# Transposes of the attention weights: singly between matmuls, or four together behind a tile

**Profiler page.** One profiled execution on the slowest core, in us unless ns is written; L12 is line 12 of the kernel. 1 busy time (PEld: TensorE's weight loads), 2 busy tenths in 40 slices (PEclk: granted clock), 3 DMA queues, 4 the chain that ended last, 5 costly groups with the idle time before them and its releaser, 6 DMA issues. The chain is left out here.

```text
span 2542.6 us, 49034 instructions
## 1 busy us (share of the span) xinstructions
PE 2350.1 (92%) x20413; PEld 1875.4 (74%) x20416; DVE 945.0 (37%) x2345; ACT 938.9 (37%) x1743; POOL 726.6 (29%) x498
## 2 busy tenths in 40 slices
PE   4569999999999999999999999999997589779999
PEld 2258888888888888888788787878885259667887
DVE  7713333333333333333333333333332573354121
ACT  1125252534425253443535244352524312334140
POOL 5423232323223232223233232322321021014140
PEclk9789999999999999999999999999998775589999
DMA  4331010101101010110101011010100300024130
GB/s 176 100 99 49 18 43 30 39 22 40 42 27 43 30 40 22 39 40 30 43 28 38 25 39 39 30 43 18 43 18 6 155 1 1 0 62 129 62 98 19
DMA packets 53501, 116.19 MB, mean 46 GB/s; under 512 B 29312, under 2 KB 30208, under 8 KB 51104
## 3 DMA queue, kind: packets, MB, share of 16 engines
q1 hardware_dynamic: 50976, 108.85, 13.2%
q10 hardware_dynamic: 2304, 4.20, 0.5%
HBM read 100.41 MB, written 12.62 MB: 44 GB/s over the span
## 5 line engine op out<-in xcount | busy, mean ns | idle before, releaser
L792 PE MATMUL b_kv<-b_hi,w_hi 128*128 128x366 f32 (+2 forms) x1280 | 431.0, 337 | 20.6 <-POOL b_lo L518 20.6
L568 ACT ACTIVATE b_kT<-b_kv,b_kb 128x366 f32<-128x366 f32 (+2 forms) x320 | 169.6, 530 | 716.0 <-PE b_kv L794 715.6
L793 PE MATMUL b_kv<-b_lo,w_hi 128*128 128x366 f32 (+2 forms) x1280 | 399.9, 312 | 0.0
L794 PE MATMUL b_kv<-b_hi,w_lo 128*128 128x366 f32 (+2 forms) x1280 | 397.4, 310 | 0.0
L667 DVE COPY b_V<-b_kv 122x512 f32<-122x512 f32 (+2 forms) x208 | 143.9, 692 | 610.0 <-PE b_kv L813 610.0
L698 DVE CUSTOM_DVE_ANT_0 b_S<-b_s,b_rb 128x366 f32<-128x366 f32 (+2 forms) x640 | 276.1, 488 | 239.6 <-PE b_s L851 239.4
L811 PE MATMUL b_kv<-w_hi,b_hi 128*122 128x512 f32 (+2 forms) x832 | 353.2, 425 | 0.0
L812 PE MATMUL b_kv<-w_lo,b_hi 128*122 128x512 f32 (+2 forms) x832 | 327.9, 394 | 0.0
L813 PE MATMUL b_kv<-w_hi,b_lo 128*122 128x512 f32 (+2 forms) x832 | 327.9, 394 | 0.0
L792 PEld LDWEIGHTS b_kv<-b_hi,w_hi 128*128 128x128 f32 x1280 | 241.5, 189 | 81.7 <-issue 62.5
L874 PE MATMUL b_t<-b_ident,b_S 128*123 128x128 f32 (+1 forms) x1664 | 261.1, 280 | 18.6 <-ACT b_pt L603 14.0
(11 more groups left out here) (185 smaller groups left out, 3206.5 us busy)
## 6 DMA issues: line engine op xcount, KB each, us to landing
b_raw<-in_ctx_txt SPq DMA_DIRECT2D x48, 732.0 KB, 4.2
f_wraw<-in_w_up_gate SPq DMA_DIRECT2D x32, 512.0 KB, 3.6
b_raw<-in_ctx_img SPq DMA_DIRECT2D x16, 516.0 KB, 3.5
b_raw<-in_ctx_txt SPq DMA_DIRECT2D x16, 512.0 KB, 3.4
a_wd<-in_w_down SPq DMA_DIRECT2D x1, 4096.0 KB, 18.4
q_spill<-a_qs SPq DMA_DIRECT2D x16, 256.0 KB, 5.7
wd_spill<-a_wd SPq DMA_DIRECT2D x4, 1024.0 KB, 5.9
b_q<-q_spill SPq DMA_DIRECT2D x16, 256.0 KB, 3.3
```

Source lines behind the costliest of these rows:

```text
L568: nc.scalar.activation(kT[:, oc, 0:n], k_ps[:, 0:n], ACT.Identity, bias=bias).then_inc(k_done, 1)
L792: pe.matmul(out, w_hi[:, w, c, o], h[:, c, :], start=c == 0, stop=False)
L793: pe.matmul(out, w_hi[:, w, c, o], l[:, c, :], start=False, stop=False)
L794: last = pe.matmul(out, w_lo[:, w, c, o], h[:, c, :], start=False, stop=c == C - 1)
```

**Old kernel.**

| | before |
|---|---|
| median of three runs, us | 2549.82 (2542.17 to 2549.96) |
| profiled execution: its time, its span, us | 2544.44, 2542.6 |
| mean granted TensorE clock | 0.943 |
| TensorE matmuls busy, us | 2350.1 (92%) |
| TensorE weight loads busy, us | 1875.4 (74%) |
| VectorE, ScalarE, GpSimd busy, us | 945.0, 938.9, 726.6 |
| the transposes (L874): count, busy us, mean ns | 1664, 261.1, 280 |
| idle of TensorE just before them, us | 18.6, of it 14.0 for ScalarE's copy (L603) |

**Computes.**

```python
ctx_img, ctx_txt = context[:, :257], context[:, 257:]
q = rms_norm(linear(x, q_w, q_b), norm_q_w).reshape(B, L, NH, HD)
k = rms_norm(linear(ctx_txt, k_w, k_b), norm_k_w).reshape(B, -1, NH, HD)
v = linear(ctx_txt, v_w, v_b).reshape(B, -1, NH, HD)
k_img = rms_norm(linear(ctx_img, k_img_w, k_img_b), norm_k_img_w).reshape(B, -1, NH, HD)
v_img = linear(ctx_img, v_img_w, v_img_b).reshape(B, -1, NH, HD)
out = (attention(q, k, v) + attention(q, k_img, v_img)).reshape(B, L, 512)
return linear(out, o_w, o_b)
```

**Patch.** Each group's transposes, from the second group on, are issued one at a time after the 5th, 7th, 9th and 11th of the twelve matmuls of a key or value tile. The wait for the buffer comes with the first of them. The group's number and the tile that it belongs to are the same; the sixteen matmuls of group n stay behind the tile. The first group of a batch, and those of the last batch, keep their four transposes together.

```diff
+BETWEEN = (5, 7, 9, 11)
-                def keys(b, bb, u, slot, oc):
+                def keys(b, bb, u, slot, oc, turning=None):
...
+                    k = 0
                     for c in range(C):
-                        pe.matmul(out, w_hi[:, w, c, o], h[:, c, :], start=c == 0, stop=False)
-                        pe.matmul(out, w_hi[:, w, c, o], l[:, c, :], start=False, stop=False)
-                        last = pe.matmul(out, w_lo[:, w, c, o], h[:, c, :], start=False, stop=c == C - 1)
+                        for weight, data in ((w_hi, h), (w_hi, l), (w_lo, h)):
+                            last = pe.matmul(out, weight[:, w, c, o], data[:, c, :], start=k == 0, stop=k == 3 * C - 1)
+                            k += 1
+                            if turning is not None and k in BETWEEN:
+                                turn(*turning, BETWEEN.index(k))
                     last.then_inc(k_mm, 1)
...
-                def turn(b, n):
+                def turn(b, n, i):
...
-                    if n:
-                        copied(pe, b, n - 1)
-                    else:
-                        copied(pe, b - 1, NG - 1)
-                    if t < SHARED:
-                        pe.wait_ge(etxt_done, NP * b + 4 * r + 4)
-                    elif (t, r) == (SHARED, 0):
-                        pe.wait_ge(pimg_done, b + 1)
-                    for i in range(4):
-                        last = pe.transpose(t_ps[0:m, i * P:(i + 1) * P], S[:, 4 * r + i, col:col + m], ident[:])
-                    last.then_inc(pt_mm, 1)
+                    if i == 0:
+                        if n:
+                            copied(pe, b, n - 1)
+                        else:
+                            copied(pe, b - 1, NG - 1)
+                        if t < SHARED:
+                            pe.wait_ge(etxt_done, NP * b + 4 * r + 4)
+                        elif (t, r) == (SHARED, 0):
+                            pe.wait_ge(pimg_done, b + 1)
+                    ins = pe.transpose(t_ps[0:m, i * P:(i + 1) * P], S[:, 4 * r + i, col:col + m], ident[:])
+                    if i == 3:
+                        ins.then_inc(pt_mm, 1)
...
                         for oc in range(C):
-                            keys(b, bb, u, slot, oc)
+                            keys(b, bb, u, slot, oc, turning=inside(b - 1, u, oc))
                             if oc == 1:
                                 previous(b, bb, u, 1)
-                            if not first:
-                                behind(b - 1, 1 - bb, u, oc)
+                            if b and u == 0 and oc == 0:
+                                for i in range(4):
+                                    turn(b - 1, 0, i)
+                            if place(b - 1, u, oc) is not None:
+                                weigh(b - 1, 1 - bb, place(b - 1, u, oc))
```

More of the change, by code:

```diff
@@ L790, in keys, with values @@
                     o = slice(oc * P, (oc + 1) * P)
+                    k = 0
                     for c in range(C):
-                        pe.matmul(out, w_hi[:, w, c, o], h[:, c, :], start=c == 0, stop=False)
-                        pe.matmul(out, w_hi[:, w, c, o], l[:, c, :], start=False, stop=False)
-                        last = pe.matmul(out, w_lo[:, w, c, o], h[:, c, :], start=False, stop=c == C - 1)
+                        for weight, data in ((w_hi, h), (w_hi, l), (w_lo, h)):
[3 more added lines that the diff above has]
+                                turn(*turning, BETWEEN.index(k))
                     last.then_inc(k_mm, 1)
-                def values(b, bb, u, slot, t, midway=None):
+                def values(b, bb, u, slot, t, midway=None, turning=None):
                     g = UNITS * b + u
@@ L809, in values @@
                     k = slice(at, at + m)
+                    n = 0
                     for c in range(C):
-                        pe.matmul(out, h[:, c, k], w_hi[:, w, c, :], start=c == 0, stop=False)
-                        pe.matmul(out, h[:, c, k], w_lo[:, w, c, :], start=False, stop=False)
-                        last = pe.matmul(out, l[:, c, k], w_hi[:, w, c, :], start=False, stop=c == C - 1)
+                        for data, weight in ((h, w_hi), (h, w_lo), (l, w_hi)):
+                            last = pe.matmul(out, data[:, c, k], weight[:, w, c, :], start=n == 0, stop=n == 3 * C - 1)
+                            n += 1
+                            if turning is not None and n in BETWEEN:
+                                turn(*turning, BETWEEN.index(n))
                         if midway is not None and c == 1:
@@ L894, in weigh @@
                     last.then_inc(pv_mm, 1)
[L896 to L899, removed]
                 def spread(b):
@@ L908, in spread, with place @@
                     last.then_inc(rs_mm, 1)
[L910 to L917, removed]
+                def place(b, u, i):
+                    n = FIRST_GROUP[u] + i - (1 if u == 0 else 0)
+                    return n if b >= 0 and n >= 0 and i < GROUPS_OF[u] + (1 if u == 0 else 0) else None
@@ L919, in step, with inside @@
+                def inside(b, u, i):
+                    n = place(b, u, i)
+                    return None if n is None or n + 1 == NG else (b, n + 1)
                 def step(b, bb):
-                    first = static_zero(b)
                     for u in range(UNITS):
                         slot = (UNITS * bb + u) % 2
-                        n0 = FIRST_GROUP[u]
                         previous(b, bb, u, 0)
                         for oc in range(C):
-                            keys(b, bb, u, slot, oc)
+                            keys(b, bb, u, slot, oc, turning=inside(b - 1, u, oc))
@@ L931, in step @@
                         for t in range(UNIT_TILES[u]):
-                            values(b, bb, u, slot, t, midway=(b, u) if t == UNIT_TILES[u] - 1 else None)
-                            if not first and GROUPS_OF[u] == 6:
-                                behind(b - 1, 1 - bb, u, C + t)
+                            values(b, bb, u, slot, t, midway=(b, u) if t == UNIT_TILES[u] - 1 else None,
+                                   turning=inside(b - 1, u, C + t))
+                            if place(b - 1, u, C + t) is not None:
+                                weigh(b - 1, 1 - bb, place(b - 1, u, C + t))
@@ L935, in step @@
                             if t == 0:
                                 norms(b, u)
-                                if u == UNITS - 1 and not first:
+                                if u == UNITS - 1 and b:
                                     spread(b - 1)
@@ L948, in _ @@
                 scores(B - 1, 1, UNITS - 1, 1)
-                turn(B - 1, 0)
-                for n in range(NG):
-                    finish(B - 1, 1, n)
+                for n in range(NG + 1):
+                    if n < NG:
+                        for i in range(4):
+                            turn(B - 1, n, i)
+                    if n:
+                        weigh(B - 1, 1, n - 1)
                 spread(B - 1)
```

**Effect.** Run time went up by 4.1%.

| | before | after |
|---|---|---|
| median of four runs, us | 2547.41 (2542.17 to 2549.96) | 2649.34 (2644.86 to 2656.77) |
| ratio, 95% interval | | 1.0406 (1.0375 to 1.0436) |
| profiled execution: time, span, us | 2544.44, 2542.6 | 2650.07, 2648.3 |
| one batch in the loop, mean of 14, us | 112.2 | 119.4 |
| idle of TensorE before the transposes, us | 18.6 | 95.1 |

The account below looks back on a forecast made before the run. The prediction took the PE array (TensorE) as the limit through the attention over the context. Its terms, 75 us for breaking up groups plus waits of 54 and 28 us, summed to 157 us, giving 2707 us, range 2620 to 2765.

Parts of the forecast that it names:

- whatever TensorE's queue waits is paid in full: Attention over the context: TensorE, busy for 92% of the span, is the limit, so extra time or waits there count fully.
- 75 us for breaking up the groups: 375 groups with transposes standing singly: 0.2 us more each for switching between transposes and matmuls, 75 us.
- Standing singly, each transpose pays this switch: Per group: 0.71 us against 0.44 before, 0.27 us more, taken as 0.2 us since part of a load should hide.
- 54 us for the third key tile of units two to five: The next group's transposes wait about 0.9 us for ScalarE's copy, in four units of 15 batches: 54 us.
- 28 us for the first unit: Second group's wait for ScalarE: seven matmuls (1.2 us) and scores (0.7 us) now stand behind it, 1.9 us, 28 us in all.
- The other copies have just enough room: Apart from the third key tiles and the first unit's second group, no copy was expected to cause a wait.
- The strongest way to the other side: Single transposes hide their loads, costing about 0.04 us: 105 us saved against 82 us of waits, 2527 us; chance of faster 4%.

**Why the prediction was right in direction and range, and wrong in two of its steps.**

The main cause of the loss is that the single PSUM buffer of the transposes is asked for before ScalarE or VectorE can have copied it out. TensorE, which bounds this stage, stands still seven times a batch instead of once. Idle before the transposes rose from 18.6 to 95.1 us, and each wait costs about 0.27 us beyond that; behind the longest one TensorE's clock also fell to 1.2 GHz for some 3 us in every second batch of the profiled execution. With the four transposes of each of the seven groups that wait put back behind their tile, and the other 18 left single, the kernel took 2543.59 us, ratio 1.000 to the kernel before.

- **That whatever TensorE's queue waits is paid in full: held.** A batch grew from 112.2 to 119.4 us, and all of it lies at the seven places that wait.
- **75 us for breaking up the groups: wrong; it costs nothing.** This is the step that failed, and the larger error: "Standing singly, each transpose pays this switch", taken at 0.2 us a group. I had read 0.35 us for four transposes and 0.09 us for one switch back to the matmuls behind them. The 0.44 us are better read as four times 0.11: a single transpose between two matmuls costs 0.11 us as well (1077.56 to 1078.00 is 0.44 us with it, 0.33 without). With the seven groups that wait behind their tile and the other 18 of a batch single, the time was that of the kernel before, where 0.2 us a group would have made 54 us.
- **54 us for the third key tile of units two to five: held.** There ScalarE does two activations and a cast before the copy that the next transposes wait for; I had put 0.9 us on each. The four places cost 0.97, 0.61, 0.64 and 1.17 us, 3.4 us a batch, 51 us in 15 batches. With ScalarE's copy moved ahead of its 1.4 us cast and nothing else changed, the time fell by 51 us, to 2598.52 us.
- **28 us for the first unit: held for the wait that I had named, but two others and the clock came on top, the second step that failed.** The seven matmuls and the scores that now stand behind the second group's wait made that stretch 1.81 us longer, 27 us in 15 batches (I had said 1.9). In every second batch the clock was at 1.2 GHz behind this wait (granted clock 0.50 from 479.30 to 482.30 us), and the stretch 1.45 us longer still, 11 us in all. That the clock would stay at its full rate I had taken for granted. "The other copies have just enough room" was wrong: since the tile is done later, VectorE takes up the scores later and its copy comes 0.90 us too late for the third key tile, and ScalarE's comes 0.19 us too late for the fourth. These cost 1.16 and 0.47 us a batch, 24 us.
- **The sum.** 0 + 51 + 27 + 11 + 24 us, less 0.3 us a batch where single transposes are shorter (5 us), is 108 us against 102 measured. Mine was 75 + 54 + 28. The 75 us that weren't there, less 35 us that I had not counted (clock and two more copies), are most of the 58 us between forecast and time. The two errors went opposite ways, so part of the nearness is luck: the two waits alone, 82 us, would have given 2632 us, near the lower end of the range. The kernel before, which I had put at 2549.82 us, took 2547.41 us in the comparison, 2 us more of the difference.
- **The strongest way to the other side**, a faster kernel, needed single transposes at 0.04 us. They cost 0.11 us.

What the 0.11 us are made of is an inference. The weight loads (PEld) of the kernel after, behind the single transpose at 1077.72:

```profile
1077.72 0.19 PEld L795 LDWEIGHTS b_kv<-b_lo,w_hi 128*128 128x128 f32 x1
1077.83 0.19 PEld L795 LDWEIGHTS b_kv<-b_hi,w_lo 128*128 128x128 f32 x1
```

The load for the matmul behind the transpose starts with the transpose, and the next load starts 0.11 us later. So it looks as if the transpose, which streams for a short time, doesn't cover this load, and as if that happens once for each transpose, singly or in a row. The Trainium skill, "TensorE: Matmul & The Clock Gate", section "LDWEIGHTS (loading the stationary operand)", puts a load at its number of columns over 1.2, in ns; for 128 columns that gives an estimate of 107 ns. The distance of 0.11 us agrees with it; the duration that the trace marks for a load, 0.19 us, does not. That uncovered loads are the mechanism was not tested by itself; that breaking up has no price was.

The waits have two parts that I hadn't told apart. With the transposes together behind the tile and only the wait moved to the fifth matmul, the kernel took 2596.27 us, half of the loss. Most of the other half comes because the transposes, once inside the tile, no longer stand between the tile's end, which starts ScalarE's work, and the next request: 0.95 us of wait in the fifth unit became 0.36 us with them behind it. About 8 us of it are the clock, which fell in 2 of 14 batches there and in 7 of 14 in the kernel after. Asking four matmuls later, with all groups still single, took 2569.70 us, a quarter of the loss.

What stays open: whether single transposes with enough room everywhere would be faster than the kernel before. The four distances with scores ahead of a group, 0.13 to 0.19 us shorter each, promise about 0.6 us a batch, 10 us; no run showed it. Open too is in which batches the clock falls behind a wait of this length.

**What to carry to other kernels.**

Moving work earlier in the queue of the engine that bounds the time also moves its waits earlier. For each such wait compare the releaser's chain (here 2.6 us from the end of the tile to the end of the copy) with the room left before the new request (3.0 us before, 1.6 us after), and count in that room the moved work itself, which may have filled it. Price short instructions by start-to-start distances, in a row and singly, before putting a price on a switch: four in a row may pay it four times already.

**What the runs showed of the hardware that was not expected.**

- A 128-column fp32 transpose costs TensorE 0.11 us, whether it stands between two fp32r matmuls of 366 columns (0.44 us for the three, against 0.33 us for two) or in a row of four (0.44 us for four, with the longer start of the next matmul).
- A wait inside a row of matmuls costs more than the profile marks as idle: 2.37 us were marked, the transpose started 2.53 us later than without a wait, and the matmul behind it 0.10 us later again. With only the seven groups that wait single, the stretch with the third key tile of the second unit grew by 0.34 us with no idle marked at all; the gap there was under 0.1 us.
- Standstills of 2.3 us inside otherwise unbroken matmuls brought the clock down in every second batch of the kernel after: granted clock 0.50 (1.2 GHz) for 3 us behind the wait at 479.28 us, 1.00 behind the same wait a batch later. The same wait doesn't always do it: with the transposes behind the tile and only the wait early the stretch behind it was longer in 2 of 14 batches, with ScalarE's copy ahead of its cast in 9, with only the seven groups single in 11. With the wait at 1.7 us (single transposes asked for four matmuls later) all 14 batches took the same time at that place, 15.83 us.
